# Two-layer transformer block: the first layer's rotation of queries and keys moves to GpSimd and ScalarE, and the transfers of a stack are queued term by term

## The diff under test

- In layer one, all chunks but the first four of stage 0 are rotated elsewhere. ACT copies the two halves of the features, exchanged and with the bias, into `rope_b` (`swap`, two instructions on 64 partitions) and the chunk itself with the bias into its slot. POOL then multiplies one by sin, the other by cos, and subtracts (`rotate`, three instructions). That is 28 of 32 chunks.
- The first four chunks of stage 0 get slots of their own, in the first quarter of `PT`, which nothing else uses yet. Before, two slots of `proj` were used in turn, and a chunk waited for the `third` of the one two before it.
- A stack's twelve transfers are twelve steps of the planner, sorted by term: six of the first term, four of the second, two of the third. Each waits for the four chunks of its own term only.
- The transfer of the maxima (`send`) is issued by SP, in the same queue as the stacks, and no longer by ACT.
- The ones under the keys are no longer one POOL memset: ACT writes them by heads (`ones`, 16 instructions, exp of 0 times `cos`).
- `bias` is four pieces for two row tiles each, and each piece of the feed-forward waits for its own.
- `wmax` and `init` come only after the last `third` of stage 1.

The diff, cut to its core:

```diff
-STACK_NS = 15000
+
+STACK = sorted(((i, kind) for i in range(len(Q_PARTS)) for kind in range(2)), key=lambda s: (Q_PARTS, K_PARTS)[s[1]][s[0]])
+STACK_TERM = [(Q_PARTS, K_PARTS)[kind][i] for i, kind in STACK]
...
+ROTATED = [(k, c) for k, (_, l) in enumerate(STAGES) if l == 0 for c in range(NW) if k or c >= NW // 2]
...
+    if step[0] == "qk" and step[1:] in ROTATED:
+        return "act"
...
-    job("dve", ("init", 0), 2400, 60e3, [("sp", ("weights", 1))])
-    job("pool", ("wmax",), 1000, 0.0, [("dve", ("init", 0))])
+    job("dve", ("init", 0), 2400, 60e3, [("sp", ("weights", 1)), ("pool", ("third", 1, NW - 1))])
+    job("pool", ("wmax",), 13000, 60e3, [("dve", ("init", 0))])
+    for h in range(HEADS):
+        job("act", ("ones", h), 1050, 50e3 + 3e3 * h, [("act", ("second", 0, 3))] + [("act", ("ones", h - 1))] * (h > 0))
...
-        job("pool", ("bias", k), 4600, at(0.1), [("dve", ("norm", k, i)) for i in range(4)]
-            + ([("dve", ("fold",))] if l else [("sp", ("weights", 1))]))
+        for i in range(4):
...
+            if (k, c) in ROTATED:
+                i = ROTATED.index((k, c))
+                used = [("pool", ("rope",) + ROTATED[i - 1])] if i else [("dve", ("qk", 0, NW // 2 - 1))]
+                job("act", ("swap", k, c, 0), 690, due, [("pe", ("qk", k, c))] + used)
+                job("act", ("swap", k, c, 1), 690, due, [("pe", ("qk", k, c))] + used)
+                job("act", ("qk", k, c), 690, due, [("act", ("swap", k, c, i)) for i in range(2)] + slot)
+                job("pool", ("rope", k, c), 3850, due, [done])
+                done = ("pool", ("rope", k, c))
...
+
+        def unit_slot(k, c):
+
+            return PT[:, 0, c, :] if k == 0 and c < NW // 2 else proj[:, c % 2, :]
...
-            def send_stack(k, ot):
-                sp.wait_ge(*part3.upto(k, NW // 2 * (ot + 1)))
-                sp.wait_ge(*part2.upto(k, NW // 2 * (ot + 1)))
-                sp.wait_ge(*part1.upto(k, NW // 2 * (ot + 1)))
+            def send_stack(k, ot, n):
+
+                term = STACK_TERM[n]
+                if n == STACK_TERM.index(term):
+                    sp.wait_ge(*(part1, part2, part3)[term].upto(k, NW // 2 * (ot + 1)))
+                if n == 0 and k:
+                    sp.wait_ge(*st_full.upto(k - 1, (2 * ot + 2) * NEX))
+
+                turn = lane[n % LANES]
+                if k or ot or n >= LANES:
+                    sp.wait_ge(*turn.upto(k, 3 * ot + n // LANES))
...
+                sp.dma_start(stack[row:KR:len(Q_PARTS), ot * HC * T:(ot + 1) * HC * T],
+                             parts[:, term, kind, :]).then_inc(turn.sem, 16)
+
+            def send_maxima(k, g):
+                sp.wait_ge(*empty(("rows", k, g)))
                 if k:
-                    sp.wait_ge(*st_full.upto(k - 1, (2 * ot + 2) * NEX))
-                n = 0
-                for term in range(len(Q_PARTS)):
-                    for stack, kind, which in ((QS, 0, Q_PARTS), (KS, 1, K_PARTS)):
-
-                        turn = lane[n % LANES]
-                        if k or ot or n >= LANES:
-                            sp.wait_ge(*turn.upto(k, 3 * ot + n // LANES))
-
-                        sp.dma_start(stack[term:KR:len(Q_PARTS), ot * HC * T:(ot + 1) * HC * T],
-                                     parts[:, which[term], kind, :]).then_inc(turn.sem, 16)
-                        n += 1
+                    sp.wait_ge(*st_full.upto(k - 1, (g + 1) * NEX))
+                sp.dma_start(QS[KR:KM, g * GH * T:(g + 1) * GH * T], nmT[0:3 * GH * NT, :]).then_inc(negmax_in.sem, 16)
...
-            pool.memset(KS[KR:KM, :], 1.0).then_inc(ones_ok, 1)
-            pool.wait_ge(ones_ok, 2)
...
-            def bias(k):
-                pool.wait_ge(*normed.upto(k, NT))
+            def bias(k, i):
+                pool.wait_ge(*normed.upto(k, 2 * i + 2))
...
+            def rotate(k, c):
+                kind, ot, hf = chunk(c)
+                tok = slice(hf * BANK, (hf + 1) * BANK)
+                done = ROTATED.index((k, c))
+                if done == 0:
+                    pool.wait_ge(w_in["qk"], W_IN["qk"])
+                pool.wait_ge(*empty(("qk", k, c)))
+                pool.tensor_tensor(rope_b[:, :], rope_b[:, :], sin[:, tok], ALU.mult).then_inc(products, 1)
+                pool.tensor_tensor(unit_slot(k, c), unit_slot(k, c), cos[:, tok], ALU.mult).then_inc(products, 1)
+                pool.wait_ge(products, 2 * done + 2)
+
+                pool.tensor_tensor(unit_slot(k, c), unit_slot(k, c), rope_b[:, :], ALU.subtract).then_inc(rotated, 1)
...
+            def ones_below_keys(h):
+                if h == 0:
+                    act.wait_ge(w_in["qk"], W_IN["qk"])
+                act.activation(KS[KR:KM, h * T:(h + 1) * T], cos[KR:KM, :], ACT.Exp, scale=0.0).then_inc(keys_ok, 1)
...
-                if c >= 2:
+                if c >= 2 and (k or c >= NW // 2 + 2):
                     act.wait_ge(*part3.upto(k, c - 1))
+                elif k:
+                    act.wait_ge(*part3.upto(k - 1, NW - 1 + c))
+                if (k, c) in ROTATED:
+                    kind, ot, _ = chunk(c)
+                    act.activation(unit_slot(k, c), bank_of(("qk", k, c)), ACT.Identity,
+                                   bias=bcol[:, kind, ot:ot + 1]).then_inc(bank_empty["act"], 1)
+                    return
+                act.activation(unit_slot(k, c), bank_of(("qk", k, c)), ACT.Copy).then_inc(bank_empty["act"], 1)
...
+            def halves_exchanged(k, c, part):
+                kind, ot, _ = chunk(c)
+                i = ROTATED.index((k, c))
+                act.wait_ge(*full(("qk", k, c)))
+                if i:
+                    act.wait_ge(rotated, i)
                 else:
-                    act.wait_ge(*part3.upto(k - 1, NW - 1 + c))
-                act.activation(proj[:, c % 2, :], bank_of(("qk", k, c)), ACT.Copy).then_inc(bank_empty["act"], 1)
+                    act.wait_ge(*empty(("qk", 0, NW // 2 - 1)))
+                    act.wait_ge(w_in["first"], W_IN["first"])
+                to, at = ((0, P // 2), (P // 2, 0))[part]
+                half = slice(at, at + P // 2)
+                act.activation(rope_b[to:to + P // 2, :], bank_of(("qk", k, c))[half, :], ACT.Identity, bias=bcol[half, kind, ot:ot + 1])
...
             def first_part(k, c):
                 kind, ot, hf = chunk(c)
-                act.wait_ge(*empty(("qk", k, c)))
+                if (k, c) in ROTATED:
+                    act.wait_ge(rotated, ROTATED.index((k, c)) + 1)
+                else:
+                    act.wait_ge(*empty(("qk", k, c)))
                 if c == 4:
                     for turn in lane:
                         act.wait_ge(*turn.upto(k, 3))
                 if c == 0 and k:
                     for turn in lane:
                         act.wait_ge(*turn.upto(k, 0))
-                act.activation(parts[:, 0, kind, hf * BANK:(hf + 1) * BANK], proj[:, c % 2, :], ACT.Copy).then_inc(part1.sem, 1)
...
-
-            def send_maxima(k, g):
-                act.wait_ge(*empty(("rows", k, g)))
-                if k:
-                    act.wait_ge(*st_full.upto(k - 1, (g + 1) * NEX))
-                act.dma_start(QS[KR:KM, g * GH * T:(g + 1) * GH * T], nmT[0:3 * GH * NT, :]).then_inc(negmax_in.sem, 16)
...
-                if c >= 2:
+                if c >= 2 and (k or c >= NW // 2 + 2):
                     dve.wait_ge(*part3.upto(k, c - 1))
...
@@ -879,7 +951,7 @@
...
-                dve.tensor_tensor(proj[:, c % 2, :], bank, rope_b[:, :], ALU.add).then_inc(emptied, 1)
+                dve.tensor_tensor(unit_slot(k, c), bank, rope_b[:, :], ALU.add).then_inc(emptied, 1)
...
-                if i == 0:
-                    dve.wait_ge(*biased.upto(k, 1))
+                dve.wait_ge(*biased.upto(k, (i // 2 if STAGES[k][1] == 0 else i) + 1))
...
-                    if k == 0 and g == 0:
-                        pe.wait_ge(ones_ok, 2)
+                    if k == 0:
+                        pe.wait_ge(keys_ok, (g + 1) * GH)
```

More of the change, by code:

```diff
@@ L282, in plan @@
             cost, due, after, lag = jobs[eng, step]
[L283 removed]
+            also = jobs[emptier(step), step][2]
+            also = also + [b for a in also if a[1][0] == "swap" for b in jobs[a][2]]
+            also = [a for a in also if a != (eng, step) and a[1][0] not in ("split", "swap")]
             jobs[eng, step] = (cost, due, after + also, lag)
```

64 lines of the change are left out of this document (39 added, 25 removed).

## The program it belongs to

```python
xn = _layernorm(x)                       # layer one
Q, K, V = proj(Wq, bq), proj(Wk, bk), proj(Wv, bv)
Q = Q * cos + _rotate_half(Q) * sin      # rotation of queries and keys, layer one alone
K = K * cos + _rotate_half(K) * sin
attn = softmax(where(causal, Q @ K.T / scale, -inf))
x = x + (attn @ V) @ Wo.T + bo + L0_ffn(xn)     # 32 slots of rank 16, two chosen per token
xn = _layernorm(x)                       # layer two
scores = (xn @ Wq) @ (xn @ Wk).T * mask  # a masked score is 0, not -inf
x = x + (softmax(scores / 32) @ (xn @ Wv)) @ Wo + L1_ffn(xn)   # one matmul with sign(weight)
```

## The kernel as it stood

| | |
|---|---|
| median of 3 runs | 1558.54 us (1558.43 to 1559.67) |
| profiled execution, whole | 1556.33 us |
| its span, first to last instruction | 1554.6 us |
| PE busy | 1466.3 us, 94% |
| DVE busy | 1136.1 us, 73% |
| ACT busy | 846.7 us, 54% |
| POOL busy | 238.8 us, 15% |
| first matmul of a row maximum | at 91.13 us |
| first matmul of a score | at 121.15 us |

### Profiler output for the unedited kernel

The page is one execution under the profiler, slowest core; times in us unless marked ns, Lnnn a source line. Parts: engine busy times, 40 slices in busy tenths (PEclk is TensorE's granted clock), DMA queues, the critical chain, the costliest instruction groups (busy, mean ns, idle before and its releaser), DMA issues.

```text
span 1554.6 us, 26942 instructions
## 1 busy us (share of the span) xinstructions
PE 1466.3 (94%) x10398; PEld 816.4 (53%) x10398; DVE 1136.1 (73%) x2546; ACT 846.7 (54%) x1661; POOL 238.8 (15%) x196
## 2 busy tenths in 40 slices
PE   4599989999999999999899999999999999999997
PEld 3345445565556554565445654556455655457444
DVE  7887887776776677757787688867677678785851
ACT  2115544547575755656444465454766576565664
POOL 6211302003021302013011021100302130201000
PEclk9779999999999999999999999999999999999999
DMA  5124040040304003140400503004021300304000
GB/s 184 37 45 83 2 83 2 1 83 2 83 2 83 1 17 67 25 113 2 83 2 1 123 16 73 11 1 83 2 51 34 82 2 2 83 4 107 2 2 28
DMA packets 44094, 66.27 MB, mean 43 GB/s; under 512 B 7328, under 2 KB 18880, under 8 KB 43968
## 3 DMA queue, kind: packets, MB, share of 16 engines
q1 hardware_dynamic: 40800, 63.77, 18.2%
q10 hardware_dynamic: 3168, 0.79, 0.2%
HBM read 9.23 MB, written 4.19 MB: 9 GB/s over the span
## 4 chain that ended last, share of the span: by engine, by line
PE 81%; DVE 9%; ACT 5%; issue 2%; DMA 1%; POOL 1%; ACTq 0%; SPq 0%; POOLq 0%; DVEq 0%
PE WB L1040 24%; PE O L1187 16%; PE WB L1140 15%; PE ST L1165 14%; ACT PT L744 4%; PE ST L1168 3%; PE WB L1143 3%; DVE mxa L978 2%; PE WB L1195 2%; DVE mxb L978 1%; PE WB L1065 1%; DMA KS<-parts 1%; PE WB L1203 1%; DVE attn L1012 1%; PE WB L1106 1%
## 5 line engine op out<-in xcount | busy, mean ns | idle before, releaser
L744 ACT ACTIVATE PT<-ST 128x512 f32<-128x512 f32 (+1 forms) x1216 | 626.3, 581 | 338.4 <-PE ST L1168 258.4
L978 DVE TENSOR_REDUCE mxa<-WB 128x1 f32<-128x512 f32 (+3 forms) x864 | 526.8, 662 | 116.9 <-PE WB L1143 72.2
L1165 PE MATMUL ST<-QS,KS 99*128 99x512 bf16 (+3 forms) x1536 | 433.7, 330 | 16.8 <-ACT PT L744 11.7
L1140 PE MATMUL WB<-KS,QS 96*128 96x512 bf16 (+3 forms) x1536 | 437.0, 333 | 7.9 <-DVE attn L1012 4.6
L1187 PE MATMUL O<-PT,Vaug 128*17 128x512 f32 (+3 forms) x3072 | 287.4, 492 | 5.4 <-ACT PT L744 4.2
L978 DVE TENSOR_REDUCE mxb<-WB 128x1 f32<-128x384 f32 (+3 forms) x352 | 212.7, 633 | 49.8 <-PE WB L1143 49.2
L1165 PEld LDWEIGHTS ST<-QS,KS 99*128 99x128 bf16 x1536 | 147.5, 98 | 170.6 <-ACT PT L744 73.2
L1140 PEld LDWEIGHTS WB<-KS,QS 96*128 96x128 bf16 x1536 | 148.4, 99 | 152.2 <-DVE mxa L978 34.6
L1143 PE MATMUL WB<-negmask,identb 128*128 128x128 bf16 x1024 | 200.8, 223 | 0.0
L1168 PE MATMUL ST<-negmaskT,identb 128*128 128x128 bf16 x1024 | 198.2, 220 | 0.0
L1187 PEld LDWEIGHTS O<-PT,Vaug 128*17 128x17 f32 x3072 | 70.8, 97 | 152.3 <-issue 100.4
(11 more groups left out here) (139 smaller groups left out, 1341.7 us busy)
## 6 DMA issues: line engine op xcount, KB each, us to landing
QS<-parts SPq DMA_DIRECT2D x96, 256.0 KB, 5.0
KS<-parts SPq DMA_DIRECT2D x96, 256.0 KB, 5.0
x<-in_x SPq DMA_DIRECT2D x4, 1024.0 KB, 5.6
out<-x SPq DMA_DIRECT2D x8, 512.0 KB, 2.9
QS<-nmT ACTq DMA_DIRECT2D x32, 24.0 KB
w_q<-in_w_q SPq DMA_DIRECT2D x2, 256.0 KB, 6.1
w_k<-in_w_k SPq DMA_DIRECT2D x2, 256.0 KB, 6.0
cos<-in_cos SPq DMA_DIRECT2D x1, 512.0 KB, 5.2
```

What stands on the lines that cost most here:

```text
L744: act.activation(PT[:, q % PT_SLOTS, j:j + n, 0:wd], src, ACT.Exp, scale=float(SCALE[STAGES[k][1]])).then_inc(exp_done.sem, 1)
L978: dve.tensor_reduce(dst, bank, AX.X, ALU.max).then_inc(emptied, 1)
L1140: mm = pe.matmul(bank[:, q * wd:(q + 1) * wd], QS[0:KR, h + qb * P:h + (qb + 1) * P], KS[0:KR, h + seg * BANK:h + seg * BANK + wd], start= ...
L1165: mm = pe.matmul(ST[:, o + i * wd:o + (i + 1) * wd], KS[0:KM, h + kb * P:h + (kb + 1) * P], QS[0:KM, h + q0:h + q0 + wd], start=True, stop ...
```

## A guess before measuring

PE, busy 94% of the span, was taken as the bound, so gains come from its waits, chiefly in the opening. 1556.33 - 19.5 - 4.5 = 1532.3 us, with 2.2 us to the runs' median 1534.5 us; range 1514 to 1553.

## On the chip

Run time went down by 2.4%.

The changed kernel takes 1521.51 us (1516.99 to 1525.52, 4 runs) beside 1558.49 us of the kernel before on the same chip: a ratio of 0.9761 with a 95% interval of 0.9732 to 0.9789. It is 37 us faster. The profiled execution took 1520.53 us with a span of 1518.4 us, where before it was 1554.6 us, so the two traces differ by 36.2 us.

What follows compares the result with a forecast made beforehand.

Steps and rivals of the forecast that it cites:

- The two chains to the first row maximum: Opening: stack transfers done at 49.3 us, DVE's last value bank emptied at 50.5; first row maximum at 53 instead of 91.1.
- the contention term: Gating in the opening: DVE's two-input instructions wait for POOL beside them, 6 us, bounds 0 and 7.
- contention: Rival, chance 0.13: gating instructions each wait for POOL, gating ends 17 us later, the opening gives 2.5; 1551.5 us.
- only moved: Rival, chance 0.04: stage 0's attention grows by what the opening loses, as DVE paces the row maxima; 1558 us.
- ACT in the way: Rival, chance 0.07: ACT's copies in three attention stretches cost PE 1.8 us a chunk, 43 us; 1582 us.
- signs of being wrong: Among them: PE idle above 21 us over the attention stretches of stages 0, 3 and 4 together.
- the gap: PE's waits behind the first group of maxima: moved work may gain or lose up to 5 us there; taken as 0.
- the moved work: PE work put behind the first row maximum: nine blocks, 15.6 us, plus `fold` and five transposes, 3 us; 18.6 us.
- The relief: Attention stretches of stages 0, 3 and 4: DVE loses rotation, PE idles 4.5 us less, bounds -10 and +11.
- What was costed at nothing: ACT's added copies and `ones` (10 to 20 us), and sends queued on SP: taken to cost no time.
- more comes back: Rival, chance 0.12: three stretches pack like stage 5 and the wait behind the first maxima fills; 1523, with better clock 1518.

Runs made afterwards that it cites:

- after_again: The changed kernel run once more with nothing altered; 1519.9 us, ratio .9758 to the kernel before.
- gate_wait: Changed kernel in which only POOL's first rotation (chunk 4 of stage 0) waits for PE's first hidden block, every engine's order kept; 1519.8 us.
- rot0: Changed kernel with DVE again rotating stages 1, 4 and 5; only stage 0's four later chunks stay on ACT and POOL; 1528.9 us.
- b_memset: Kernel before with one edit alone: ACT writes the ones under the keys instead of the POOL memset; 1547.3 us, ratio .9928.
- u_memset: Changed kernel with the ones under the keys again one POOL memset at the start; 1529.1 us, ratio .9814 to the kernel before.
- send_act: Changed kernel with the sends of the row maxima issued by ACT again instead of SP; 1524.1 us, ratio .9777 to the kernel before.
- u_terms: Changed kernel with all twelve transfers of a stack waiting for all three terms, as before; 1521.5 us, ratio .9764 to the kernel before.
- gate_free: Changed kernel with POOL's bias and stage 0 rotation starting only behind the first half of the gating, PE's order changed too; 1529.8 us.
- rot_none: Changed kernel with DVE rotating all 32 chunks again and POOL none; 1536.6 us, ratio .9862 to the kernel before.
- u_wmax: Changed kernel with `init` and POOL's reduction `wmax` moved back into the opening; 1533.2 us, ratio .9844 to the kernel before.

## Looking back

### Why the prediction was right, and which terms were mis-sized

**The two chains to the first row maximum: right in their terms, and the 53 us partly by luck.** Forecast 53 us, measured 53.05. `veps` lost its 9.47 us (172 ns now; undone, PE's first transpose is 9.4 us later). The four chunks of 3.14 us ended at 31.3 us (forecast 31.5), the first transfer was issued at 32.03 (32.1), the last at 43.90; with 4.5 us to landing that is 48.4 us (49.3). The gating beside POOL took 12.56 us from 32.39 to 44.95 us, where it had taken 6.74 us before: the contention term was set at 6 us and is 5.8. DVE emptied the last value bank at 50.79 us (50.5). But the forecast let PE wait for that and then do one `hU` of 1.73 us. PE went on at 45.68 us, when two earlier banks were empty, and did twelve matmuls, a chunk and two `hU`, in 7.37 us, 4.3 us of it at a granted clock of 0.50. It was released some 5 us earlier and worked some 5.6 us longer than forecast, and the two cancelled. The rivals contention and only moved fell with this and with the time; ACT in the way fell with the waits: for ACT's copies PE waits 2.6 us in all from stage 1 on (in after_again), for its exponentials 15.6 us, where it was 14.7 before. PE idle ahead of the first maximum was to fall from 39 to 24 us and fell to 22.1. One of the prediction's signs of being wrong was seen, narrowly: PE idles 21.4 us over the three stretches together, above its 21.

**The stretch behind the first group: the term that was mis-sized most.** The prediction put it so: "The group of maxima itself I leave at its length", and what lies behind it "can hide in the gap (gain up to 5) or stall by its hand-offs (loss up to 5). I take 0." The size of the moved work was right. The groups by line from the end of the first group of maxima to stage 1, first before, then after (count, busy us, mean ns, idle before):

```profile
L1040 PE MATMUL WB<-w_v,ghT 128*128 128x256 f32 x88 | 21.6, 388 | 2.9 <-ACT ghT L722 2.9
L1040 PE MATMUL WB<-w_u,xT 128*128 128x512 f32 x40 | 20.3, 632 | 2.8 <-DVE mxb L978 2.8
...
L1106 PE MATMUL WB<-ident,gh 128*128 128x128 f32 x44 | 6.7, 275 | 0.0
```

```profile
L1111 PE MATMUL WB<-w_v,ghT 128*128 128x256 f32 x128 | 30.7, 384 | 0.0
...
L1111 PE MATMUL WB<-w_u,xT 128*128 128x512 f32 x56 | 27.3, 612 | 0.0
...
L1177 PE MATMUL WB<-ident,gh 128*128 128x128 f32 x64 | 10.5, 293 | 0.0
...
L1111 PE MATMUL WB<-w_f,later_v 128*128 128x256 f32 x4 | 1.0, 378 | 0.0
```

Five `ffn` (+9.1 us), four `hU` (+7.0), twenty transposes (+3.8) and `fold` (+1.0) are 20.9 us by these lines, which count each block to the modelled end of its last matmul, where neighbours overlap. By the steps of the chain, 1.73 us for each of nine blocks, 0.44 for four transposes and, at the blocks' step, 0.87 for `fold`, they are the 18.6 that were taken. But the stretch grew by 9.99 us only. So the gap gave 8.6 us by the steps (10.9 by the lines), not 0, and more than its upper bound of 5. Three things are seen in it. The two hand-offs that PE waited for here before, 2.9 us for `ghT` and 2.8 us for the last maxima, are gone; PE's idle time in the stretch went from 8.41 to 5.54 us. The stretches at 1.2 GHz grew fewer: summed as length times the missing share of the granted clock, in cuts of 6 us, they cost 6.5 us before and 3.5 after. And the lines whose counts stayed are 4.4 us shorter together. These overlap, so they aren't a sum. What the clock is worth here can be read from gate_wait: it has the same matmuls behind its first group and the same 5.53 us of idle time, but 0.6 us of slow clock instead of 3.5, and the stretch is 2.8 us shorter (214.1 us). In the forecast moved work was added at its length to a stretch that was neither full nor at full clock.

Of the clock the rows show this: before the change PE stood for 0.2 us at a time, for DVE, from 93 to 97 us among the first maxima, and the granted clock was 0.73 from 95 to 100 us and 0.50 from 100 to 110. In the kernel after PE was idle from 36.8 to 45.7 us and the clock 0.50 from 40 to 50, then 1.00 to 60; again PE stood for 0.2 us at a time from 55 to 60, and the clock was 0.52 and 0.50 until 75. The mean of the piece to the end of the group hardly changed (0.86 and 0.84), but that piece is 38 us shorter.

**The relief: right in sign, too small, and of another kind.** It was forecast as 4.5 us of PE idle time in the stretches of stages 0, 3 and 4. The two traces show 8.24 us from stage 1 on, and the runs by groups some 9. Stage 0's share would lie ahead of that, and rot0 shows no more than 0.7 us there. But PE's idle time in stages 3 and 4 went from 9.05 and 5.54 us to 8.68 and 7.19, not down. From stage 1 to the end PE is idle 39.9 us before and 38.9 after; its busy time for the same 8778 matmuls is what fell, from 1196.2 to 1189.0 us. Part of it is the clock: it takes 11.9 us there in the kernel before, in seven dips below 0.95 (cuts of 6 us), and 8.9 us after the change. This holds in all traces: 11.9 to 15.4 us in the four kernels in which DVE rotates the chunks of stages 1, 4 and 5, 8.5 to 10.3 in the eight others. Less idle time and clock, the rest is 1183.4 to 1185.0 us in the four and 1179.4 to 1180.7 in the eight. So these 4 us of busy time go with the rotation too. What makes them isn't settled: no line alone shows them.

**What was costed at nothing** stayed near it: `ones` (b_memset and u_memset), the sends (send_act, 0 to 4 us), the transfers' order (u_terms, 0).

**The sum.** Forecast -38.1 + 18.6 + 0 - 4.5 = -24.0; measured in the same cuts -37.95 + 18.6 - 8.6 - 8.24 = -36.2 us. The terms that were off are the gap, by 8.6, and the relief, by 3.7 us. Of the rivals "more comes back" was the nearest, 1518 to 1523 us, and its mechanism, the gap filled and the later stages better packed, holds in the first half; in the second half it is the better clock, in part, and not the packing.

### What to carry to other kernels

Before a change that moves work past a wait, cut the trace where the count of matmuls ahead is equal on both sides, here the first score of the next stage: earlier cuts moved by 38 us for a gain of 28, by 5 us for a loss of 8 (gate_free) and by 5 us the wrong way for nothing (u_terms). Put the slow clock beside the idle time in that cut: gate_free and rot_none idle like the changed kernel and lose 6.8 and 8.5 us by the clock. Work that moves into a stretch paced by another engine should not be priced at its length until the waits and the clock in that stretch have been read. And a slow engine is not helped by taking away its neighbour's contention alone: look at who holds the buffers while the neighbour waits (gate_wait).

### What the runs showed of the hardware

- Two streams of elementwise instructions on SBUF tiles slow both engines: VectorE's prefix additions went from 0.42 to 1.39 us each, and GpSimd's products of the rotation took 1.45 us beside them and 1.26 to 1.27 us later in the same trace.
- Around GpSimd's `partition_all_reduce`, 0.38 us by the trace, its queue stood 13.7 us in u_wmax with no wait shown, and everything behind it waited.
- One kernel's opening repeated to 0.1 us in two executions (290.6 and 290.5 us), while two later stages differed by 1.6 and 4.3 us, and the medians of its two sets of runs by 1.7 us.
